# A long convolution and a per-sequence matrix in one kernel: the result of each head copied, stored and reloaded by halves

## The chip, the cores and the metric

The kernel runs on one core of one Trainium2 chip. A core has TensorE (PE, with its weight loads as PEld), VectorE (DVE), ScalarE (ACT), GpSimd (POOL) and SyncE (SP), which only issues transfers here; ACT issues transfers too. The metric is the device time of one execution in microseconds: three executions of the kernel before took 1251.84 us in the median (1251.38 to 1254.03).

## The reference

`x` is 128 sequences of 64 heads with 1024 steps, float32. First each head is convolved along its steps with a filter `K[h]` of length 1024 that is made from small parameters; what lies past a sequence's own length is masked, and the result is added to `x`. Then each sequence picks one of 16 matrices of 1024 by 1024 by its adapter number, and every row is multiplied with it and added.

```
K  = 2 * real(sum_n Ct[h,n] * exp(dtA[h,n] * l))            # 64 filters of 1024 taps
y  = irfft(rfft(x, 2048) * rfft(K, 2048))[..., :1024] + x * D[:, None]
x1 = x + y * (l < length[b])                                # first result
out = x1 + einsum('bsi,boi->bso', x1, weight[adapter[b]])   # second result
```

The lengths are drawn from 78 to 907, so 912 columns of the convolution suffice; the kernel reads the lengths on the device and then takes the branch of `width` 912 (`NARROW`).

## The kernel before

There are two stages. The **filter stage** handles the 64 heads one after the other; the **tile stage** gathers the 128 sequences by adapter into 69 tiles of two sequences and multiplies each with its matrix. The change lies in the filter stage.

**One head on TensorE.** The 128 sequences' rows of head h lie in `x_in[s]`, 128 partitions by 1024 steps, in a ring of four buffers (s = h % 4, `UNROLL`). `turn_head` transposes them in eight chunks of 128 into `turned_ps`. Products go on in two parts of float32r, high and low, for the sake of precision. `convolve` then multiplies the turned chunks `u_split` (stationary) with a Toeplitz strip of the filter `t_split` (moving) into `prod_ps`, three times: high by high, high by low, low by high. `prod_ps` has two buffers of two banks of 512 columns. Each of the three sums runs over m = 0 to 6 (chunks), and for each m over the two halves of the columns (0 to 511 and 512 to 911): 11 matmuls, 33 in all, and one small matmul (L1127) for the last 16 columns. In program order TensorE does `turn_head(h+1)` and then `convolve(h)`.

**The other engines, for head h.** ACT: `high_parts(h)` (two small copies into `t_tail` and one of the strip into `t_split`, L499 and L500; it waits until the product of head h-2 is finished, `conv_done`), then `store_x1(h-2)` (waits for `x1_done` and issues the store, L510), then `rows_high(h)` (L479). DVE: `low_parts(h)` (L808, L810 and, through `rows_low`, L795, L797), then `take(h-1)` (L911), and after it, in some heads, a step of something else (`between`). `take` copies the product over the old rows in `x_in[s]` wherever the step lies within the sequence's length (`reach`); it waits for `conv_done` of its head. POOL: `copy_tail` (L395) copies 32 columns of the rows four times for the last chunk.

**The ring of rows.** ACT stores `x_in[s]` as x1 of head h to DRAM. SP waits for that store (`x_stored[s]`) and then loads the rows of head h+4 into the same buffer (`load_rows`, L267); `turn_head(h+4)` waits for `x_loaded[s]`, and so does `copy_tail`. SP's order is one list: for each head `load_strip(h)` (L263, waits for `strip_used`, which DVE sends after the low part of head h-2's strip), the wait for the store of head h-4, `load_rows(h)`, and, behind some heads, one transfer of 256 KB of a weight matrix (`load_quarter`, L251).

**What runs beside it.** The filters are made in five groups; the last steps of the factors for 48 heads run as `between` on DVE (one for each of heads 2 to 9, 128 by 1536) and on POOL (L422, L425; each waits for `t_low` of a certain head and stands ahead of the `copy_tail` of head 5 and 6 in POOL's list). The first matrix is loaded into `raw` in four pieces of four quarters, and DVE turns and splits one piece in four heads: `turn` (L928 and L930) after the first of them, `high` (L934) after the second, `low` (L938) after the third. This happens in heads 20 to 35 for the first matrix, in heads 40 to 47 for two pieces of the second matrix, and one `turn` each follows head 48 and head 60.

**Between the stages.** After the last head's store ACT reads four numbers of a table (L544), waits for the four `x_stored` and issues the loads of the first tiles (L550); TensorE does 84 idle transposes in the meantime.

Of the kernel before, what the change touches and what calls it, by code (L numbers as in the profile page):

```python
# [13 lines left out]
P = 128  # L14
# [3 lines left out]
CH = L // P  # L18
# [40 lines left out]
def cond_resid_kernel(nc, x, length, adapter, log_dt, c_in, log_a_real, a_imag, d_in, weight, out):  # L59
# [4 lines left out]
    with ExitStack() as ctx:  # L64
# [128 lines left out]
        x_loaded = [sem(f"x_loaded{i}") for i in range(UNROLL)]  # L193
        x_stored = [sem(f"x_stored{i}") for i in range(UNROLL)]
# [7 lines left out]
        t_low = sem("t_low")  # L202
        conv_done = sem("conv_done")
        reach_ready = sem("reach_ready")
        x1_done = sem("x1_done")
# [25 lines left out]
        DECAY_AT = 7  # L231
        STARTS_AT, TILES_AT = 12, 14
# [13 lines left out]
        def _(sp):  # L246
# [18 lines left out]
            def load_rows(h, s):  # L265
                rows_of_head = x[:, h, :] if isinstance(h, int) else x[:, bass.ds(h, 1), :].rearrange("b o l -> b (o l)")
                sp.dma_start(x_in[s][:, :], rows_of_head).then_inc(x_loaded[s], 16)  # L267

            def load_heads(it, first=0, end=UNROLL):
                for s in range(first, end):  # L270
                    h = it * UNROLL + s
                    load_strip(h, s)

                    sp.wait_ge(x_stored[s], it * 16)
                    load_rows(h, s)

            with nc.allow_non_contiguous_dma(reason="rows of 1 to 4 KB, and small parameters"):
# [7 lines left out]
                for s in range(UNROLL):  # L285
                    load_rows(s, s)
# [17 lines left out]
                load_piece(0, 0)  # L304
# [3 lines left out]
                first_its = GH // UNROLL  # L308
                load_heads(1)
                for s in range(UNROLL):  # L310
                    load_heads(2, s, s + 1)
                    load_quarter(0, 1, s)
                for s in range(UNROLL):
                    load_heads(first_its - 1, s, s + 1)
                    load_quarter(0, 2, s)
                    if s >= 2:
                        store_filters(s)

                sp.wait_ge(k_stored[2], 16)
                for s in range(UNROLL):  # L320
                    load_heads(first_its, s, s + 1)
                    load_quarter(0, PIECES - 1, s)
                    if s == 1:
                        store_filters(4)
                for g in (3, 4):
                    sp.wait_ge(k_stored[g], 16)
                with sp.Fori(first_its + 1, NEXT_WEIGHT) as it:
                    load_heads(it)
# [21 lines left out]
        def _(pool):  # L350
# [38 lines left out]
            def copy_tail(it, s):  # L389

                pool.wait_ge(x_loaded[s], it * 16 + 16)
# [62 lines left out]
        def _(act):  # L454
# [47 lines left out]
            def store_x1(it, s):  # L502
                h = it * UNROLL + s
                act.wait_ge(x1_done, h + 1 + FREE)
# [3 lines left out]
                dst = places[:, :, c, t, :] if isinstance(h, int) else places[  # L508
                    :, :, bass.ds(c, 1), bass.ds(t, 1), :].rearrange("b q c t l -> b q (c t l)")
                act.dma_start(dst, x_in[s][:, :].rearrange("b (q l) -> b q l", q=4)).then_inc(x_stored[s], 16)  # L510

            with nc.allow_non_contiguous_dma(reason="rows of 1 to 4 KB"):
                first_its = GH // UNROLL
                for h in range(GH):
                    it, s = h // UNROLL, h % UNROLL
                    high_parts(it, s)
                    if h >= 2:
                        store_x1((h - 2) // UNROLL, (h - 2) % UNROLL)
# [8 lines left out]
                    if h == DECAY_AT:  # L527
                        decay(PARTS[LAST], 2 * LAST + 2)
                with act.Fori(first_its, H // UNROLL) as it:
# [4 lines left out]
                for s in (2, 3):  # L534
                    store_x1(H // UNROLL - 1, s)
# [44 lines left out]
                for s in range(UNROLL):  # L580
                    act.wait_ge(x_stored[s], 16 * H // UNROLL)
# [37 lines left out]
        def _(dve):  # L619
# [285 lines left out]

            def take(it, s, width):
# [4 lines left out]
                V.copy_predicated(x_in[s][:, 0:width], reach[:, 0:width], prod_ps[:, s % BUFS, 0:width]  # L911
# [384 lines left out]
```

## Time and profile before

| what | value |
|---|---|
| median of three executions | 1251.84 us |
| the profiled execution's own time | 1243.52 us |
| its span, first to last instruction | 1241.7 us |
| mean granted clock of TensorE | 0.993 |
| PE, DVE, ACT, POOL busy | 95%, 68%, 25%, 18% |
| chain that ended last | PE 87%, transfers 7%, DVE 2%, "issue" 2%, ACT 1%, POOL 1% |
| PE in `convolve` (L1112) | 2115 matmuls, 359.6 us |
| PE in the tile stage (L1248) | 3312 matmuls, 752.4 us |

The filter stage runs to about 465 us, the tile stage from 477 to 1229.5 us. Busy time of PE is that of pipelined matmuls whose ends are modelled. The chain that ended last is followed back from the last instruction to what released each step. The rows that a reader needs are in their own section below.

### The profile page before, as it was taken

Reading aid. Unit: us, or ns where it says so; the run is one execution under the profiler, and the core shown is the slowest. Engines: PE = TensorE matmul, PEld = TensorE weight load, DVE = VectorE, ACT = ScalarE, POOL = GpSimd, SP = SyncE. Lnnn points to the kernel's source line nnn. Section 1 sums busy time; section 2 is a strip of 40 time slices with the busy share of each in tenths; the row PEclk is TensorE's granted clock in tenths of the full one; section 3 lists DMA queues with packets and bytes.
Section 4 is the critical chain, followed back from the end, with each engine's and each line's share of the span. In section 5 each row is a group of like instructions: output and inputs, shape, how many; then the busy total and the mean of one; then the engine's idle time right before and its main releaser. Section 6 shows DMA issues by size and latency. Waiting matters only on the chain.

```text
span 1241.7 us, 23100 instructions
## 1 busy us (share of the span) xinstructions
PE 1184.5 (95%) x6242; PEld 1041.4 (84%) x6243; DVE 843.1 (68%) x821; ACT 315.7 (25%) x423; POOL 225.2 (18%) x169
## 2 busy tenths in 40 slices
PE   2789999999999999999999999999999999999996
PEld 1788999999999997888888888888888888888884
DVE  7777768886886665998746685644649839929620
ACT  2453333333333331211111111111111211111110
POOL 3220000000000001222222222122222323222210
PEclk9989999999999999999999999999999999999998
DMA  2669888889888858998757776665747948958522
GB/s 73 189 202 261 232 279 262 266 258 267 264 266 270 257 171 192 210 214 213 203 126 186 195 190 172 166 163 126 187 127 185 220 118 195 204 134 186 135 69 45
DMA packets 154827, 238.39 MB, mean 192 GB/s; under 512 B 14114, under 2 KB 112546, under 8 KB 154786
## 3 DMA queue, kind: packets, MB, share of 16 engines
q1 hardware_dynamic: 90882, 134.61, 42.6%
q10 hardware_dynamic: 63904, 103.31, 28.6%
q8 instruction: 17, 0.28, 0.1%
q14 instruction: 24, 0.20, 0.1%
HBM read 170.46 MB, written 70.03 MB: 194 GB/s over the span
## 4 chain that ended last, share of the span: by engine, by line
PE 87%; DMA 7%; DVE 2%; issue 2%; ACT 1%; POOL 1%; ACTq 0%; SPq 0%; POOLq 0%; DVEq 0%
PE prod_ps L1248 61%; PE prod_ps L1112 21%; PE turned_ps L1070 4%; DMA x_dram<-x_in 4%; DMA x_in<-in_x_dram 2%; ACT t_split L500 0%; PE turned_ps L1095 0%; DMA strip<-kpad_dram 0%; DVE x_in L911 0%; POOL x_tail L395 0%; DMA xn<-x_dram 0%; POOL big L422 0%; POOL big L425 0%; PE prod_ps L1127 0%; ACTq L544 0%
## 5 line engine op out<-in xcount | busy, mean ns | idle before, releaser
L1248 PE MATMUL prod_ps<-wt,u_split 128*128 x3312 | 752.4, 390 | 2.7 <-ACT u_split L561 2.7
L1248 PEld LDWEIGHTS prod_ps<-wt,u_split 128*128 128x128 f32 x3312 | 622.6, 188 | 132.3 <-issue 3.0
L1112 PE MATMUL prod_ps<-t_split,u_split 128*128 128x400 f32 (+6 forms) x2115 | 359.6, 328 | 8.3 <-ACT t_split L500 8.3
L1112 PEld LDWEIGHTS prod_ps<-t_split,u_split 128*128 128x128 f32 x2115 | 342.7, 191 | 17.4 <-DVE route L830 8.4
L436 POOL TENSOR_TENSOR u_split<-plain,u_split 128x1024 fp32r<-128x1024 f32 x69 | 181.4, 2628 | 578.1 <-ACT u_split L561 578.1
L568 ACT COPY res<-prod_ps 128x1024 f32<-128x1024 f32 x69 | 70.1, 1015 | 586.0 <-PE prod_ps L1248 541.1
L1008 DVE STREAM_TRANSPOSE plain<-xn 128x1024 f32<-128x1024 f32 x69 | 84.7, 1228 | 189.4 <-POOL u_split L436 180.1
L938 DVE TENSOR_TENSOR wt<-raw,wt 128x2048 f32 (+1 forms) x64 | 177.1, 2768 | 9.0 <-DVE wt L934 9.0
L930 DVE STREAM_TRANSPOSE raw<-raw 128x2048 f32<-128x2048 f32 x64 | 147.9, 2312 | 2.2
L911 DVE COPY_PREDICATED x_in<-reach,prod_ps 128x912 f32<-128x912 int32 x64 | 78.6, 1228 | 77.3 <-PE prod_ps L1127 76.4
L934 DVE CAST wt<-raw 128x2048 f32 (+1 forms) x64 | 84.1, 1313 | 39.6 <-issue 39.1
L395 POOL COPY x_tail<-x_in 128x128 f32<-128x128 f32 x64 | 24.3, 380 | 371.7 <-DMA x_in<-in_x_dram 363.8
L1070 PE MATMUL turned_ps<-ident,x_in 128*128 128x128 f32 x449 | 64.7, 285 | 24.0 <-issue 8.3
L561 ACT CAST u_split<-plain 128x1024 fp32r<-128x1024 f32 x69 | 72.7, 1053 | 50.7 <-DVE plain L1008 50.7
L810 DVE TENSOR_TENSOR t_split<-strip,t_split 128x1024 fp32r<-128x1024 f32 x64 | 78.5, 1227 | 0.8
L479 ACT CAST u_split<-turned_ps 128x1024 fp32r<-128x1024 f32 x64 | 65.0, 1015 | 51.1 <-issue 32.1
L499 ACT CAST t_tail<-strip 32x16 fp32r<-32x16 f32 x128 | 25.8, 201 | 200.3 <-PE prod_ps L1127 195.0
L1070 PEld LDWEIGHTS turned_ps<-ident,x_in 128*128 128x128 f32 x449 | 49.2, 143 | 24.7 <-issue 9.6
L797 DVE TENSOR_TENSOR u_split<-turned_ps,u_split 128x896 fp32r<-128x896 f32 x63 | 68.8, 1092 | 0.8
L500 ACT CAST t_split<-strip 128x1024 fp32r<-128x1024 f32 x64 | 67.2, 1049 | 0.7
L928 DVE SCALAR_TENSOR_TENSOR raw<-eye,quad_mask,raw 128x256 f32<-128x256 f32 x64 | 51.9, 810 | 2.0 <-DMA raw<-in_L_cond_weight_dram 2.0
L795 DVE TENSOR_TENSOR u_split<-turned_ps,u_split 32x128 fp32r<-32x128 f32 x63 | 18.2, 289 | 16.3 <-ACT u_split L479 11.1
(175 smaller groups left out, 201.0 us busy)
## 6 DMA issues: line engine op xcount, KB each, us to landing
raw<-in_L_cond_weight_dram SPq DMA_DIRECT2D x256, 256.0 KB, 5.5
xn<-x_dram ACTq DMA_DIRECT2D x138, 256.0 KB, 2.8
out_dram<-res ACTq DMA_DIRECT2D x138, 256.0 KB
x_in<-in_x_dram SPq DMA_DIRECT2D x64, 512.0 KB, 4.5
strip<-kpad_dram SPq DMA_DIRECT2D x64, 512.0 KB, 4.8
x_dram<-x_in ACTq DMA_DIRECT2D x64, 512.0 KB, 5.2
kpad_dram<-kmat SPq DMA_DIRECT2D x3, 64.0 KB, 3.9
kpad_dram<-kmat SPq DMA_DIRECT2D x1, 48.0 KB, 6.5
```

The source lines that it names most:

```text
L436: nc.gpsimd.tensor_tensor(low, plain[:, :], high, ALU.subtract).then_inc(tile_low, 1)
L561: nc.scalar.copy(u_split[s][:, 0, :, :].rearrange("p c b -> p (c b)"), plain[:, :]).then_inc(tile_high, 1)
L568: nc.scalar.copy(res[s][:, :], prod_ps[:, s, :]).then_inc(out_copied, 1)
L810: V.tensor_tensor(t[:, 1, :], strip[s % BUFS][:, ::-1], t[:, 0, :], ALU.subtract).then_inc(t_low, 1)
L911: V.copy_predicated(x_in[s][:, 0:width], reach[:, 0:width], prod_ps[:, s % BUFS, 0:width]).then_inc(x1_done, 1)
L930: V.transpose(rp, rp).then_inc(w_turned, 1)
L934: V.tensor_copy(hi, rp).then_inc(w_high, 1)
L938: V.tensor_tensor(lo, rp, hi, ALU.subtract).then_inc(w_ready, 1)
L1008: V.transpose(plain[:, :].rearrange("p (c o r) -> p o c r", c=CH, r=32), xn[s][:, :].rearrange("p (o c r) -> p o c r", c=CH, r=32)).then_i ...
L1070: ins = T.matmul(dst[:, P * c:P * c + P], lhs, ident[:, :], is_transpose=True, start=(c % 4 == 0), stop=(c % 4 == 3), skip_group_check=True)
L1112: ins = T.matmul(acc[:, lo:hi], u[:, lhs, m, :], t[:, rhs, lo - P * m:hi - P * m], start=(m == 0 and (lhs, rhs) == (0, 0)), stop=last, ski ...
L1248: ins = T.matmul(prod_ps[:, s, HALF * half:HALF * half + HALF], u_split[s][:, lhs, c, :], wt[:, bass.ds(at_buf + at_w, HALF)], start=(c == ...
```

## The change

Each head's result is treated in two halves of 512 steps. `x_loaded` and `x_stored` become two semaphores for each buffer. SP loads the rows by two transfers of 256 KB, each behind the store of its own half. `turn_head` waits for the second half only ahead of its fifth chunk, and `copy_tail` waits for the second half. In `convolve` the high by high sum goes through the first half's columns and then the second's; then come high by low and low by high of the first half (`first_half_done`), and then the same two of the second half. DVE has a new `take_first` ahead of `take`; `take` copies the columns from 512 on. ACT issues the store of the first half of head h-1 behind `rows_high(h)`, and that of the second half of head h-2 where it issued the whole store before. Ahead of `convolve(h)` TensorE also waits for `x1_first_done` of head h-2. Before the tile stage ACT waits for eight `x_stored` instead of four.

The quarters of the first weight are loaded one behind each of heads 6 to 21. Before, the first piece (four quarters) came ahead of the second group of filters, and the other twelve behind heads 8 to 19. The stores of the filter groups stay behind heads 14, 15 and 17, and the waits for them ahead of heads 16 and 20.

```diff
+            def load_rows(h, s, half):
+                part = slice(HALF * half, HALF * half + HALF)
...
+                sp.dma_start(x_in[s][:, part], rows_of_head[:, part]).then_inc(x_loaded[s][half], 16)
...
                     load_strip(h, s)
-                    sp.wait_ge(x_stored[s], it * 16)
-                    load_rows(h, s)
+                    for half in range(2):
+                        sp.wait_ge(x_stored[s][half], it * 16)
+                        load_rows(h, s, half)
...
-                load_piece(0, 0)
                 store_filters(1)
...
+                for h in range(UNROLL, NEXT_WEIGHT * UNROLL):
...
+                    load_heads(h // UNROLL, h % UNROLL, h % UNROLL + 1)
+                    quarter = h - FIRST_QUARTER
+                    if 0 <= quarter < 4 * PIECES:
+                        load_quarter(0, quarter // 4, quarter % 4)
...
-            def store_x1(it, s):
+            def store_x1(it, s, half):
                 h = it * UNROLL + s
-                act.wait_ge(x1_done, h + 1 + FREE)
+                act.wait_ge(x1_done if half else x1_first_done, h + 1 + (FREE if half else 0))
...
                         high_parts(it, s)
-                        store_x1(it if s >= 2 else it - 1, (s - 2) % UNROLL)
+                        store_x1(it if s >= 2 else it - 1, (s - 2) % UNROLL, 1)
                         rows_high(s, it * UNROLL + s)
+                        store_x1(it if s >= 1 else it - 1, (s - 1) % UNROLL, 0)
...
+            def take_first(it, s):
+                h = it * UNROLL + s
+                dve.wait_ge(first_half_done, h + 1)
+                V.nop(nofuse=True)
+                V.copy_predicated(x_in[s][:, 0:HALF], reach[:, 0:HALF], prod_ps[:, s % BUFS, 0:HALF]
+                                  ).then_inc(x1_first_done, 1)
...
-                V.copy_predicated(x_in[s][:, 0:width], reach[:, 0:width], prod_ps[:, s % BUFS, 0:width]
+                V.copy_predicated(x_in[s][:, HALF:width], reach[:, HALF:width], prod_ps[:, s % BUFS, HALF:width]
...
                             low_parts(it, s, width)
+                            take_first(it if s else it - 1, (s - 1) % UNROLL)
                             take(it if s else it - 1, (s - 1) % UNROLL, width)
...
-                products(0, 0)
+                for half in range(2):
+                    products(0, 0, half)
                 if between is not None:
                     between()
                 pe.wait_ge(t_low, h + 1)
-                products(0, 1)
+                products(0, 1, 0)
                 pe.wait_ge(u_low, h + 1 + FREE)
-                ins = products(1, 0)
+                products(1, 0, 0).then_inc(first_half_done, 1)
+                products(0, 1, 1)
+                ins = products(1, 0, 1)
```

## Rows read from the trace of the kernel before

**Rows 1.** The page's first part: busy time, share of the span, instructions.

```profile
PE 1184.5 (95%) x6242; PEld 1041.4 (84%) x6243; DVE 843.1 (68%) x821; ACT 315.7 (25%) x423; POOL 225.2 (18%) x169
```

**Rows 2.** Busy time of each engine by stretch, granted clock, DMA share, GB/s.

```profile
77.20:84.00 6.80, 5.40 (x18) 5.18 (x19) 3.97 (x5) 2.40 (x2) 1.64 (x2) 0.50 0.79 259
99.00:121.40 22.40, 19.54 (x152) 18.54 (x151) 17.33 (x35) 7.99 (x13) 1.82 (x3) 1.00 0.98 264
222.00:242.00 20.00, 18.48 (x123) 17.93 (x123) 15.77 (x18) 7.41 (x12) 0.91 (x4) 1.00 0.89 260
242.00:343.00 101.00, 100.77 (x673) 98.60 (x672) 80.70 (x91) 39.50 (x64) 4.53 (x15) 1.00 0.87 264
343.00:403.00 60.00, 58.39 (x389) 56.90 (x388) 43.58 (x53) 22.46 (x38) 2.73 (x10) 1.00 0.84 266
```

**Rows 3.** PE in order of time: start us, us, instruction, idle before and its releaser.

```profile
60.64 0.98 PE L1070 MATMUL turned_ps<-ident,x_in 128*128 128x128 f32 x7 [1.69 <-DMA x_in<-in_x_dram]
68.94 0.33 PE L1070 MATMUL turned_ps<-ident,x_tail 128*128 128x128 f32 x1 [0.65 <-POOL x_tail L395]
78.60 0.48 PE L1070 MATMUL turned_ps<-ident,x_tail 128*128 128x128 f32 x1 [3.15 <-POOL x_tail L395]
107.37 0.99 PE L1070 MATMUL turned_ps<-ident,x_in 128*128 128x128 f32 x7 [1.71 <-DMA x_in<-in_x_dram]
...
221.91 0.98 PE L1070 MATMUL turned_ps<-ident,x_in 128*128 128x128 f32 x7
229.49 0.98 PE L1070 MATMUL turned_ps<-ident,x_in 128*128 128x128 f32 x7 [1.14 <-DMA x_in<-in_x_dram]
...
248.90 0.98 PE L1070 MATMUL turned_ps<-ident,x_in 128*128 128x128 f32 x7
255.20 0.98 PE L1070 MATMUL turned_ps<-ident,x_in 128*128 128x128 f32 x7
```

**Rows 4.** DMA issues from 222 to 403 us: count, KB each, median us to landing.

```profile
x_in<-in_x_dram SPq DMA_DIRECT2D x28, 512.0 KB, 4.7
x_dram<-x_in ACTq DMA_DIRECT2D x28, 512.0 KB, 5.4
raw<-in_L_cond_weight_dram SPq DMA_DIRECT2D x14, 256.0 KB, 5.8
```

**Rows 5.** The same from 400 to 460 us.

```profile
x_in<-in_x_dram SPq DMA_DIRECT2D x8, 512.0 KB, 4.0
```

**Rows 6.** The same on the page, for the tile stage's loads.

```profile
xn<-x_dram ACTq DMA_DIRECT2D x138, 256.0 KB, 2.8
```

**Rows 7.** DVE and ACT in order of time, around heads 28 to 31.

```profile
237.15 0.47 DVE L928 SCALAR_TENSOR_TENSOR raw<-eye,quad_mask,raw 128x256 f32<-128x256 f32 x1
...
239.99 0.17 DVE L808 TENSOR_TENSOR t_tail<-strip,t_split 32x16 fp32r<-32x16 f32 x1
...
250.27 2.28 DVE L938 TENSOR_TENSOR wt<-raw,wt 128x2048 fp32r<-128x2048 f32 x1
...
252.59 0.17 DVE L808 TENSOR_TENSOR t_tail<-strip,t_split 32x16 fp32r<-32x16 f32 x1
...
255.46 1.23 DVE L911 COPY_PREDICATED x_in<-reach,prod_ps 128x912 f32<-128x912 int32 x1
255.47 0.41 ACT L499 CAST t_tail<-strip 32x16 fp32r<-32x16 f32 x2 [3.14 <-PE prod_ps L1127]
255.90 1.05 ACT L500 CAST t_split<-strip 128x1024 fp32r<-128x1024 f32 x1
...
257.09 0.55 ACTq L510 DMA_DIRECT2D x_dram<-x_in  x1
```

**Rows 8.** Groups by line and shape, DVE, 121 to 465 us: busy, mean ns.

```profile
L797 DVE TENSOR_TENSOR u_split<-turned_ps,u_split 128x896 fp32r<-128x896 f32 x52 | 56.8, 1092 | 0.7
L795 DVE TENSOR_TENSOR u_split<-turned_ps,u_split 32x128 fp32r<-32x128 f32 x52 | 15.0, 289 | 14.3 <-ACT u_split L479 10.5 <-DVE t_split L810 3.8
```

**Rows 9.** POOL in order of time, around head 4.

```profile
65.87 2.78 POOL L422 TENSOR_TENSOR big<-pars,steps_a 128x1536 f32<-128x1536 f32 x1 [4.15 <-DVE t_split L810]
```

More of the change, by code:

```diff
@@ L191, in cond_resid_kernel @@
         long_ready = sem("long_ready")
-        x_loaded = [sem(f"x_loaded{i}") for i in range(UNROLL)]
-        x_stored = [sem(f"x_stored{i}") for i in range(UNROLL)]
+        x_loaded = [[sem(f"x_loaded{i}_{half}") for half in range(2)] for i in range(UNROLL)]
+        x_stored = [[sem(f"x_stored{i}_{half}") for half in range(2)] for i in range(UNROLL)]
         strip_loaded = [sem(f"strip_loaded{i}") for i in range(BUFS)]
@@ L285, in _ @@
                 for s in range(UNROLL):
-                    load_rows(s, s)
+                    for half in range(2):
+                        load_rows(s, s, half)
                 sp.wait_ge(consts_ready, 1)
@@ L531, in _ @@
                         high_parts(it, s)
-                        store_x1(it if s >= 2 else it - 1, (s - 2) % UNROLL)
+                        store_x1(it if s >= 2 else it - 1, (s - 2) % UNROLL, 1)
                         rows_high(s, it * UNROLL + s)
-                for s in (2, 3):
-                    store_x1(H // UNROLL - 1, s)
+                        store_x1(it if s >= 1 else it - 1, (s - 1) % UNROLL, 0)
+                last_it = H // UNROLL - 1
+                store_x1(last_it, 2, 1)
+                for half in range(2):
+                    store_x1(last_it, 3, half)
                 act.sem_inc(out_copied, FREE)
@@ L580, in _ @@
                 for s in range(UNROLL):
-                    act.wait_ge(x_stored[s], 16 * H // UNROLL)
+                    for half in range(2):
+                        act.wait_ge(x_stored[s][half], 16 * H // UNROLL)
                 for t in range(BUFS):
@@ L1102, in convolve, with products @@
                 stacked = width < L and not (isinstance(h, int) and h == 0)
-                def products(lhs, rhs):
+                def products(lhs, rhs, half):
+                    end = min(HALF * half + HALF, width)
                     for m in range(CH - 1 if stacked else CH):
-                        for half in range(2):
-                            lo = max(P * m, HALF * half)
-                            hi = min(HALF * half + HALF, width)
-                            if lo >= hi:
-                                continue
-                            last = P * m + P >= hi and (lhs, rhs) == (1, 0)
-                            ins = T.matmul(acc[:, lo:hi], u[:, lhs, m, :], t[:, rhs, lo - P * m:hi - P * m],
-                                           start=(m == 0 and (lhs, rhs) == (0, 0)), stop=last, skip_group_check=True)
+                        lo = max(P * m, HALF * half)
+                        if lo >= end:
+                            continue
+                        last = P * m + P >= end and (lhs, rhs) == (1, 0)
+                        ins = T.matmul(acc[:, lo:end], u[:, lhs, m, :], t[:, rhs, lo - P * m:end - P * m],
+                                       start=(m == 0 and (lhs, rhs) == (0, 0)), stop=last, skip_group_check=True)
                     return ins
                 pe.wait_ge(x1_done, h - BUFS + 1 + FREE)
+                if not isinstance(h, int) or h >= BUFS:
+                    pe.wait_ge(x1_first_done, h - BUFS + 1)
                 pe.wait_ge(u_high, h + 1)
                 pe.wait_ge(t_high, h + 1)
-                products(0, 0)
+                for half in range(2):
+                    products(0, 0, half)
                 if between is not None:
```

52 lines of the change are left out of this document (24 added, 28 removed).

## The prediction

> **What bounds the kernel now.** I read the page's first part, then busy time by stretch, then TensorE in order of time, and last the transfers and DVE and ACT around one group of heads. PE is busy for 1184.5 of 1241.7 us [rows 1], so a change that adds no arithmetic and takes none away can gain only where PE stands idle. The tile stage has no such place that the change touches. In the filter stage a head takes 6.30 us from one `turn_head` to the next (248.90 to 255.20) [rows 3], and PE falls short of its window by 2.86 us in 99 to 121.4, and by 1.52, 0.23 and 1.61 us in the three stretches from 222 to 403 [rows 2]. From 121.4 to 222, and from 403 to the end of the stage, it is not idle at all. The idle times end with the rows' transfer (`x_in`): 1.71 us at 107.37, 1.14 us at 229.49 [rows 3], and others that are smaller. A wait costs a little more than it shows: from 221.91 to 229.49 are 7.58 us, 1.28 over the period, for an idle time of 1.14. With 0.14 us for each of three waits in the first stretch and some eight in the others, the ring of rows costs 2.86 + 0.4 = 3.3 us around heads 10 and 11, and 3.36 + 1.1 = 4.5 us in heads 28 to 55.
>
> Earlier there are pauses of another kind: 1.69 us for `x_in` at 60.64, then 0.65 and 3.15 us for `x_tail`, a copy on POOL [rows 3]. After the last of them the granted clock is 0.50, which is 1.2 GHz instead of 2.4, from 77.2 to 84.0 [rows 2].
>
> **Why the ring is late.** From the end of a head's product to the `turn_head` that needs the same buffer again are two periods, 12.60 us. The way is: DVE starts `take` 0.26 us after the next turn's start (255.46 against 255.20) and needs 1.23; ACT issues 0.40 later (257.09); the store lands after 5.4 and the load after 4.7 us, medians of the stretch with the waits [rows 3, 4, 7]. That is 0.26 + 1.23 + 0.40 + 5.4 + 4.7 = 11.99 us, 0.6 less than there is, so that each slower transfer shows up on PE.
>
> **What the halves change in it.** The parts of a `take` are not in the trace. Two DVE instructions that read the same kind of operand give a price by columns: 896 take 1092 ns and 128 take 289 [rows 8], 1.046 ns for each and 155 ns besides. For 912 columns 1.046 ns make 954, so that 276 ns of the 1230 are fixed; then 512 cost 0.81 and 400 cost 0.69 us, 1.50 together. The least is that the halves cost together what the whole costs, 1.23; the most that each costs as much as the whole, 2.46. As the fixed part of the nearest rows is smaller, and part of it can lie beside the next instruction, I take 1.40 (0.75 and 0.65).
>
> A load of 256 KB with 128 rows of 2 KB stands in the trace only in the tile stage: 2.8 us [rows 6]. The whole takes 4.0 where no weight is loaded [rows 5] and 4.7 where one is, so I put 2.8 + 0.7 = 3.5 us for half a load, and 5.4 - 1.2 = 4.2 for half a store. The other end is that a half lands no sooner than the whole; the weight's quarters, 256 KB too, even need 5.8 [rows 4].
>
> The second half's way is then 0.26 + 0.65 + 0.40 + 4.2 + 3.5 = 9.0 us, 3.6 less than there is. The first half's product is finished before the last two sums of the second half, so its store can be issued some 0.5 us before the head ends, and it is never the late one. POOL's `copy_tail` waits for the second half and gains the same. The waits around heads 10 and 11 (1.71 us the longest) go: 3.3 us. What is late next there is DVE, whose steps for the factors fill those heads, but only by tenths.
>
> The Trainium skill speaks against this part: "DMA: Bandwidth & Descriptors", section Bandwidth, asks for few large transfers and gives 2.0 us plus the bytes at 436 KB per us for one, so two halves pay the 2.0 twice. By its fit, an estimate since it is stated for another issuing queue, a half lands 0.6 us sooner than a whole, and the second half's way would be 10.8 us, still short of 12.6. The trace has 1.2 us between 4.0 and 2.8.
>
> **What the change adds, and who waits behind it.** TensorE: the same 33 matmuls of the same widths with as many weight loads, in another order. The short ones (128 and 144 columns) were each followed by a wide one or by the tail, and still are; I count nothing, either way. The two new waits ask for things that are long done.
>
> SP issues one more transfer per head in a list with idle time; a load of rows stands behind the head's strip as before. ACT issues one more store per head, and waits for it ahead of `high_parts(h+1)`; DVE's `low_parts(h+1)` waits behind that. This makes a ring of its own once DVE is late: `take_first` 0.75, ACT's registers and issue 0.95 (256.69 to 257.64), the copies of the strip 1.48 (255.47 to 256.95), `low_parts` 2.87 (252.59 to 255.46) [rows 7], with wake-ups about 6.2 us: just under the period of 6.30. As long as DVE is on time it costs nothing: the first half's copy then ends 0.8 us ahead of the head's end.
>
> In the heads with weight steps DVE is the longer way. After a `turn` (2.84 us, 237.15 to 239.99) a head needs 1.40 + 2.84 + 2.87 = 7.11 us, after a `low` (2.32 us, 250.27 to 252.59) 1.40 + 2.32 + 2.87 = 6.59 [rows 7]; the other two heads of the four take the 6.2 of the ring. Against 6.30 that is +0.81, +0.29, -0.1, -0.1: DVE falls behind by 0.9 us in each group of four. The whole `take` of 1.23 gave 6.94 and 6.42, and the other two heads won that back, as ACT did not wait for DVE's copy.
>
> The first `turn` brings the end of `take_first` to 0.26 + 0.65 + 2.84 + 2.87 + 0.75 = 7.4 us after the head's start, 1.1 late. The four groups of heads 20 to 35 end 3.9 late, heads 36 to 39 win back 0.4, the two groups to head 47 and the `turn` of head 48 make it 6.1. The ring of rows bears a `take_first` that ends about 3.9 us late (the 3.6 above plus 0.3). So about 2.2 us come back as waits in heads 40 to 50, of the 4.5 that go: a gain of 2.3. With the halves at 1.23 together nothing comes back (gain 4.5).
>
> The Trainium skill has a rule here as well: "VectorE: DVE Perf Modes", section on the TRN2 errata, counts 120 + columns cycles at 0.96 GHz for an operand from PSUM. By it a whole of 912 takes 1.08 us and each further instruction 0.125; the trace has 1.23 [rows 7] and the measurement decides. An addition of 0.125 instead of my 0.17 would leave about 1.5 us of waits instead of 2.2.
>
> **The early heads.** The first piece's 1 MB no longer goes ahead of head 4's rows, and the wait of 1.69 us at 60.64 ends. But the next turns wait for `x_tail`, whose copy stands behind POOL's two large steps; these wait for DVE (L422 starts at 65.87 on a `t_split`) [rows 3, 9], and DVE's list gets shorter only by the 0.5 us or so of a second half against a whole, less what `take_first` costs. I count 0.2 us; what PE saves at 60.64 it waits at 68.94. The quarters behind heads 6 to 21 load DMA as those behind heads 8 to 19 did, and the first `turn` comes at head 20, long after its piece: nothing.
>
> **Between the stages** the last `take` is 0.6 us shorter, and the store is a half; against that stand four more waits on ACT, which no row prices. I count half of the 0.6, 0.3 us (between nothing and 0.6).
>
> **Sum.** 3.3 + 2.3 + 0.2 + 0.3 = 6.1 us. The profiled execution took 1243.5 us and would take 1237.4; the median of the runs is 8.3 above that execution, and against it the forecast is 1251.84 - 6.1 = 1245.7 us.
>
> **Rivals.**
> 1. The early pauses change the clock. If PE's one longer pause ahead of 68.94 (some 2.5 us instead of 1.69 and 0.65) brings the clock down, the slow head lies in the time that PE waits at 78.60 anyway, and head 5 then runs at 2.4 GHz. At half clock 78.6 to 84.0 cost 2.7 us [rows 2]. Time 1243.0. For it: the pause is longer than the 1.69 us after which the clock stayed. Against: so did the 1.71 at 107.37.
> 2. The halves land no sooner than wholes. Then the second half's way is 0.26 + 0.65 + 0.40 + 5.4 + 4.7 = 11.4; the DMA share of 0.84 to 0.98 in the stretches with waits [rows 2] speaks for it. (The Trainium skill's rule on large transfers, in the page and section named above, points the same way.) DVE's lateness of 6.1 then finds 1.5 us of cover: 4.6 come back for the 4.5 that go, and around heads 10 and 11 half of 3.3 is left. Gain 2.1: 1249.7. Against: 2.8 us for just such a load.
> 3. Slower: DVE and ACT become the bound. The place is heads 20 to 48, the price that of the two copies. Each 0.1 us that both cost together adds about 0.3 us per group, in six groups. With 2.0 instead of 1.40 a group loses 2.7, and DVE ends 17.6 late; 13.7 come back as waits in place of 4.5, less 3.8 gained elsewhere: +5.4, or 1257.2. It decides against the change by over 2.5 us from about 1.85 for both. For it: nothing shows the price of a predicated copy's half; against: the two rows of other instructions.
> 4. The change doesn't do what it says in the heads from 28 on, because SP's list makes rows wait for a strip, which waits for DVE: the 4.5 us there stay, the rest (3.8) comes. 1248.0.
>
> **Chances and range.** Forecast 0.50 (1243.5 to 1248 its own range), rival 1 0.12, rival 2 0.18, rival 3 0.11, rival 4 0.09. A difference of 0.2%, 2.5 us, is about what can be told from none. Faster by more takes the forecast, rival 1, most of rival 4 and a small part of rival 2: 0.70; slower by more takes rival 3 and a little of 2: 0.12; the rest is 0.18. The range reaches from 1240.5 (rival 1 with all waits gone) to 1254 (rival 2 with dearer copies).
>
> **What would show it.** In the changed profile: no PE idle time for `x_in` at heads 10 and 11; two L911-like lines with 0.75 and 0.65 us; half a store near 4.2 and half a load near 3.5; PE idle in the stretch of heads 40 to 50 for `x_in`, about 2 us, and ACT's `t_tail` released by a DVE copy rather than by PE there; still a wait for `x_tail` near 78 us. The forecast is wrong if the copies' halves exceed 0.95 us each, if the half transfers stay above 4.7 us, or if a head without a wait is longer than 6.30 us on PE.

## The result, and the profile after

Four executions of the changed kernel took 1229.44 to 1234.81 us, 1233.2 in the median, against 1251.61 for four of the kernel before beside them; the ratio of the runs compared is 0.987 [0.983, 0.991]. The forecast was 1245.7 with 1240.5 as the low end: in these runs the change gains three times the 6.1 us forecast. Later sets of runs, on three chips, put the kernel before at 1246.4 to 1246.7 in the median (61 executions, 1238 to 1257) and the change at 1233.9 (six, 1231.4 to 1235.0), ratio 0.989 [0.986, 0.993]. One of the 61, that of 1257 us, counts as a slow execution; the other 60 end at 1254. So about 5 of the 18 us between the first medians belong to the first four executions of the kernel before, all of them above 1251; 12.5 to 13.5 us, twice the forecast, are the change.

The profiled execution took 1234.81 us (span 1233.1), 8.7 less than the profiled one before. First the page's first part, as [rows 1]: the work is the same, with 64 DVE instructions more.

```profile
PE 1183.1 (96%) x6242; PEld 1039.3 (84%) x6243; DVE 842.8 (68%) x885; ACT 309.6 (25%) x423; POOL 221.8 (18%) x169
```

Busy time by stretch, as [rows 2]: from, to and length, then PE, PEld, DVE, ACT and POOL busy, granted clock, DMA share and GB/s.

```profile
70.00:77.20 7.20, 7.20 (x40) 6.95 (x39) 5.76 (x8) 2.54 (x4) 3.02 (x2) 0.77 0.85 207
77.20:84.00 6.80, 6.80 (x47) 6.67 (x46) 6.19 (x8) 4.02 (x7) 0.29 (x1) 1.00 1.00 261
99.00:121.40 22.40, 22.40 (x198) 21.59 (x197) 18.48 (x44) 8.05 (x14) 0.89 (x3) 1.00 0.95 274
222.00:242.00 20.00, 19.63 (x129) 18.82 (x128) 16.72 (x22) 7.90 (x15) 0.88 (x3) 1.00 0.91 261
242.00:343.00 101.00, 98.97 (x656) 96.17 (x655) 78.06 (x106) 37.21 (x62) 6.23 (x16) 1.00 0.90 264
343.00:403.00 60.00, 59.92 (x398) 57.95 (x397) 42.47 (x60) 22.76 (x40) 2.87 (x10) 1.00 0.92 271
```

PE is full in 99 to 121.4, where 2.86 us were missing. In the three stretches from 222 to 403 it still misses 0.37, 2.03 and 0.08 us (1.52, 0.23 and 1.61 before): there the pair of profiles shows hardly a gain. PE in order of time shows where the 8.7 us lie, as [rows 3]:

```profile
64.64 0.98 PE L1087 MATMUL turned_ps<-ident,x_in 128*128 128x128 f32 x7
68.62 0.33 PE L1087 MATMUL turned_ps<-ident,x_tail 128*128 128x128 f32 x1 [2.99 <-POOL x_tail L394]
68.83 7.09 PE L1130 MATMUL prod_ps<-t_split,u_split 128*128 128x512 f32 x33
...
76.65 0.27 PE L1087 MATMUL turned_ps<-ident,x_tail 128*128 128x128 f32 x1
76.68 5.53 PE L1130 MATMUL prod_ps<-t_split,u_split 128*128 128x512 f32 x33
...
82.11 0.98 PE L1087 MATMUL turned_ps<-ident,x_in 128*128 128x128 f32 x7
...
100.98 0.98 PE L1087 MATMUL turned_ps<-ident,x_in 128*128 128x128 f32 x7
...
266.86 0.55 PE L1087 MATMUL turned_ps<-ident,x_in 128*128 128x128 f32 x3 [0.83 <-DMA x_in<-in_x_dram]
268.60 0.33 PE L1087 MATMUL turned_ps<-ident,x_tail 128*128 128x128 f32 x1 [1.19 <-POOL x_tail L394]
```

Of the three pauses for `x_in` and `x_tail` of [rows 3] between 60 and 79 us one is left. Behind it a product takes 7.09 us instead of 5.53, at half clock (69.8 to 73.2), and head 6 then finds its `x_tail` ready. The turn of head 7 starts at 82.11 instead of 86.61, that of head 12 at 114.88 instead of 122.79, that of head 63 at 444.92 instead of 453.24. So 4.5 us come ahead of head 7, 3.4 around heads 10 and 11, 0.3 in heads 17 to 63 and 0.3 in the tile stage.

Transfers from 222 to 403 us, as [rows 4]: a half lands about when a whole did (4.7 us for a load and 5.4 for a store).

```profile
x_in<-in_x_dram SPq DMA_DIRECT2D x57, 256.0 KB, 5.0
x_dram<-x_in ACTq DMA_DIRECT2D x57, 256.0 KB, 5.1
```

DVE's two copies, as groups of the page (busy time, mean ns of one), and what ended ACT's idle time ahead of `t_tail` in 222 to 403 us (us, times):

```profile
L918 DVE COPY_PREDICATED x_in<-reach,prod_ps 128x512 f32<-128x512 int32 x64 | 47.0, 734 | 3.8 <-PE prod_ps L1130 3.8
L926 DVE COPY_PREDICATED x_in<-reach,prod_ps 128x400 f32<-128x400 int32 x64 | 38.5, 602 | 31.7 <-PE prod_ps L1150 31.5
...
  DVE x_in L918: 55.8, 14
  PE prod_ps L1150: 38.7, 10
```

### The profile page after: what moved, and what is told of

Same layout as the page of the kernel before. It is cut to its first block, busy times and chain, and to the rows that moved or that the text cites. A ratio compares the mean times of both kernels' runs of the same rounds, so it can differ in the third digit from the quotient of the medians.

```text
span 1233.1 us, 23543 instructions
## 1 busy us (share of the span) xinstructions
PE 1183.1 (96%) x6242; PEld 1039.3 (84%) x6243; DVE 842.8 (68%) x885; ACT 309.6 (25%) x423; POOL 221.8 (18%) x169
## 4 chain that ended last, share of the span: by engine, by line
PE 82%; DVE 8%; DMA 4%; issue 3%; ACT 1%; ACTq 1%; POOL 1%; SPq 0%; DVEq 0%; POOLq 0%
PE prod_ps L1271 61%; PE prod_ps L1130 17%; PE turned_ps L1087 3%; DVE t_split L817 2%; DVE u_split L804 1%; DMA x_in<-in_x_dram 1%; DVE raw L945 1%; DMA x_dram<-x_in 1%; DVE x_in L918 1%; ACT t_split L499 1%; DVE wt L953 1%; ACTq L510 1%; DVE x_in L926 1%; DMA kpad_dram<-kmat 0%; DMA strip<-kpad_dram 0%
## 5 line engine op out<-in xcount | busy, mean ns | idle before, releaser
L953 DVE TENSOR_TENSOR wt<-raw,wt 128x2048 f32 (+1 forms) x64 | 179.7, 2807 | 9.0 <-DVE wt L949 9.0
L499 ACT CAST t_split<-strip 128x1024 fp32r<-128x1024 f32 x64 | 67.2, 1049 | 0.7
L926 DVE COPY_PREDICATED x_in<-reach,prod_ps 128x400 f32<-128x400 int32 x64 | 38.5, 602 | 31.7 <-PE prod_ps L1150 31.5
L918 DVE COPY_PREDICATED x_in<-reach,prod_ps 128x512 f32<-128x512 int32 x64 | 47.0, 734 | 3.8 <-PE prod_ps L1130 3.8
L943 DVE SCALAR_TENSOR_TENSOR raw<-eye,quad_mask,raw 128x256 f32<-128x256 f32 x64 | 49.4, 771 | 0.0
```

What stands on the lines that cost most here:

```text
L499: nc.scalar.copy(t_split[s % BUFS][:, 0, :], strip[s % BUFS][:, ::-1]).then_inc(t_high, 1)
L953: V.tensor_tensor(lo, rp, hi, ALU.subtract).then_inc(w_ready, 1)
```

## The experiments

A table first, worked out from PE in order of time in one profiled execution of each kernel. "Head 10" is the start of its turn. "Heads 17 to 63" is the time from one turn to the other less 46 periods of 6.295 us: what waits and half clock cost there (a head without a wait takes 6.30 us with the old order of TensorE's matmuls and 6.29 with the new, so these sums are good to some 0.5 us). "No overlap" means that no load of a buffer runs beside a store of it. The stretches are those with a granted clock of half (1.2 instead of 2.4 GHz) between 55 and 465 us, by their starts. Some of the profiled executions are long ones of their kernel: those of e1 and e11 were the longest of ten and of twelve, that of e10 the second longest of twelve, those of e5 and e6 the longest of six.

| kernel | rows' ring | head 10 | heads 17 to 63 | half clock from |
|---|---|---|---|---|
| before | whole | 107.37 | 4.8 | 77.2 |
| e1 before, again | whole | 110.32 | 12.4 | 61.4, 81.9, 170.6, 320.8 |
| e2 quarters only | whole | 102.47 | 10.7 | 67.2, 176.4 |
| e7 before, PE kept busy | whole | 102.86 | 6.7 | 378.7 |
| e10 whole store, half loads | no overlap | 101.62 | 15.1 | 69.9, 182.6, 315.7 |
| e11 half stores, whole load | no overlap | 104.58 | 18.9 | 68.0, 105.6, 252.3, 307.0, 426.4 |
| e3 halves only | halves | 108.55 | 1.8 | 63.4, 80.5 |
| the change; e12 | halves | 100.98; 101.12 | 4.5; 3.1 | 69.8; 70.0 |
| e4 old order on PE | halves | 99.95 | 3.2 | 67.5 |
| e8 both halves ahead | halves | 100.28 | 1.3 | 67.8 |
| e6 tail first | halves | 100.59 | 1.7 | none |
| e5 one copy | halves | 101.80 | 3.6 | 67.4, 186.9 |
| e9 one copy, tail first | halves | 101.00 | 4.0 | 173.7 |

**e1: the kernel before again.** No edit.

> The kernel before, unchanged, profiled once more. Its profiled execution took 1243.5 us, its timed ones 1251.6, so the change is worth 8.7 us against the one and 18.4 against the others. Theory A (the profiled execution was a lucky one): a new profile shows some 8 us more of PE idle time or half clock than the old one, most likely in the early pauses at 50 to 90 us, and a span near 1250. Theory B (the profiled execution is typical, and timed ones cost 8 us more outside the span): the new span is 1241 to 1243 again.

1250.79 us (1242 to 1253, ten executions), ratio 1.001 [0.999, 1.004] to the same kernel beside it. Its profiled execution is 9.8 us longer than the one that the prediction read. PE in order of time, with the longest wait for rows and the product behind it, and then its waits in 155 to 466 us (us, times, longest):

```profile
170.17 1.37 PE L1070 MATMUL turned_ps<-ident,x_in 128*128 128x128 f32 x7 [2.61 <-DMA x_in<-in_x_dram]
171.34 0.42 PE L1070 MATMUL turned_ps<-ident,x_tail 128*128 128x128 f32 x1
171.41 6.73 PE L1112 MATMUL prod_ps<-t_split,u_split 128*128 128x512 f32 x33
...
PE turned_ps L1070 <- DMA x_in<-in_x_dram: 7.6, 7, 2.6
```

The same waits in the profile that the prediction read:

```profile
PE turned_ps L1070 <- DMA x_in<-in_x_dram: 3.3, 6, 1.1
```

The kernel before has executions with much more waiting than the one profiled for the prediction: 7.6 us against 3.3 in the same stretch. Theory A holds, though more of the 9.8 us lies in heads 17 to 63 (7.6) than in the early pauses, which theory A named: head 7 starts 4.4 us later, and 2.2 of that are won back by head 17. And a wait costs more than it shows. After the 2.61 us the clock falls to half, the turn takes 1.37 instead of 0.98 us and the product 6.73 instead of 5.52. Early on the pauses were 4.61 us ahead of the turn of head 4 and 4.02 within that of head 6, both with half clock around them, and head 7 started at 91.01.

**e2, e3, e4: the parts alone.**

```diff
 # e2: the list of quarters as in the change, all else as before
+                    quarter = h - FIRST_QUARTER
+                    if 0 <= quarter < 4 * PIECES:
+                        load_quarter(0, quarter // 4, quarter % 4)
 # e3: halves as in the change, SP's list of quarters as before
+                load_piece(0, 0)
 # e4: the change, with PE's order as before
-                products(1, 0, 0).then_inc(first_half_done, 1)
-                products(0, 1, 1)
-                ins = products(1, 0, 1)
+                ins = products(1, 0)
```

> Only the first weight's quarters move to heads 6 to 21; rows are copied, stored and loaded whole. If the halves carry the gain (my sum: 5.6 of 6.1 us), this is within 2 us of before, with waits for x_in at heads 10, 11 and from 28 on as before, and only the wait near 60 us gone. If the quarters carry it (less traffic ahead of head 4's rows, and what follows for the clock), it gains over 6 us, and the early stretch to head 7 is some 4 us shorter.

> Only the halves, the quarters where they were. If the halves carry the gain: 8 us or more under before, no wait for x_in at heads 10 and 11. If both are needed: the difference to before plus that of e2 falls short of the whole 18.4 us.

> The change, but TensorE's matmuls in the old order, so that the first half ends only four matmuls (0.7 us) ahead of the second instead of 2.3 us. If the early start of the first half's copy and store shortens the ring, waits for x_in come back: 3 to 5 us over the change. If it does not matter because DVE is busy with the next head's low parts until then anyway (they end about 0.8 us ahead of the head's end in the trace), it is within 1 us of the change.

e2: 1243.96 us, ratio 1.000 [0.997, 1.002]. e3: 1237.94, ratio 0.992 [0.988, 0.996]. e4: 1231.75, ratio 0.990 [0.984, 0.996]. The halves carry most of the gain; the quarters alone show none that can be measured, though in the profile head 7 starts 3.8 us sooner (82.78): in that execution the ring loses more behind it (10.7 us). On top of the halves they are worth some 4 us (1237.9 against 1233.9; the intervals overlap), and the profiles place them early: without them head 4 waits 3.72 us for its rows and head 10 starts 7.6 us later. The order of the matmuls gives next to nothing: in the profiles a head without a wait takes 6.303 us in the old order (e4) and 6.287 in the new, about 1 us over all heads. One of e4's four executions took 1241.2 us, the other three 1230.8 to 1232.5.

**e5, e8: what in the halves does it?** e5 leaves DVE's copy whole, e8 takes the later need of the second half away.

```diff
 # e5
-                act.wait_ge(x1_done if half else x1_first_done, h + 1 + (FREE if half else 0))
+                act.wait_ge(x1_done, h + 1 + FREE)
-                V.copy_predicated(x_in[s][:, HALF:width], reach[:, HALF:width], prod_ps[:, s % BUFS, HALF:width]
+                V.copy_predicated(x_in[s][:, 0:width], reach[:, 0:width], prod_ps[:, s % BUFS, 0:width]
-                            take_first(it if s else it - 1, (s - 1) % UNROLL)
 # e8
-                    if c == CH // 2:
-                        pe.wait_ge(x_loaded[s][1], (round_ + 1) * 16)
-                pe.wait_ge(x_loaded[s][0], (round_ + 1) * 16)
+                for half in range(2):
+                    pe.wait_ge(x_loaded[s][half], (round_ + 1) * 16)
```

> The change, but DVE copies a head's result in one instruction again when the whole product is finished, and ACT issues both half stores behind it; loads and stores stay halves. Theory S (the ring is shortened by the second half's shorter copy, which ends 0.35 us sooner after the next turn's start than the whole one, 1.13 against 1.48 us, and by the later need of the second half): half of that goes, the slack at the fifth chunk falls from 1.12 to about 0.75 us in heads 24 to 51, some waits of 0.3 to 1 us come back there, and the time is 2 to 5 us above the change's. Rival P (the gain is that two transfers of a head overlap, one half stored while the other is loaded): no waits come back and the time is within 2 us of the change's.

> The change, but each turn waits for both halves of its rows ahead of the first chunk, not for the second one ahead of the fifth, 0.49 us later. Theory S (the ring has gained only about 0.35 us by the shorter copy and 0.49 by the later need; the halves together land no sooner than a whole): median slack falls from 1.12 to 0.63 us in heads 24 to 51, waits come back there, and the time is 2 to 5 us above the change's. Rival P (overlapping transfers give the gain): within 1.5 us of the change's.

1231.8 us (ratio 0.989 [0.986, 0.993]) and 1230.87 (0.989 [0.986, 0.992]). Theory S fell twice: neither the shorter copy nor the later need carries the gain. In e5 the median slack at the fifth chunk (the time by which the rows of the second half land ahead of the first transpose that needs them) even rose, from about 1.1 to about 1.8 us in heads 24 to 51, as its transfers land sooner than the change's (222 to 403 us):

```profile
x_in<-in_x_dram SPq DMA_DIRECT2D x58, 256.0 KB, 4.0
x_dram<-x_in ACTq DMA_DIRECT2D x57, 256.0 KB, 4.1
```

With the copy in one piece ACT is released by PE for all 29 heads of that stretch (the change: 10), and no turn waits after head 23: each period is 6.29 us.

```profile
  PE prod_ps L1135: 74.0, 29
```

What e5 loses it loses in one place, PE in order of time around head 22. Two waits of 1.38 and 0.72 us make the period 10.28 us, 3.99 too long; the other 1.9 us are the half clock behind them.

```profile
185.88 0.55 PE L1074 MATMUL turned_ps<-ident,x_in 128*128 128x128 f32 x3 [1.38 <-DMA x_in<-in_x_dram]
187.14 0.47 PE L1074 MATMUL turned_ps<-ident,x_tail 128*128 128x128 f32 x1 [0.72 <-POOL x_tail L392]
187.26 6.94 PE L1117 MATMUL prod_ps<-t_split,u_split 128*128 128x512 f32 x33
```

**e10, e11: is it the overlap of store and load?** Both from e5, one copy. In e10 the store is whole and the loads are halves, in e11 the stores are halves and the load is whole, so that no load of a buffer runs beside its store.

```diff
 # e10
-                    for half in range(2):
-                        sp.wait_ge(x_stored[s][half], it * 16)
-                        load_rows(h, s, half)
+                    sp.wait_ge(x_stored[s][1], it * 16)
+                    for half in range(2):
+                        load_rows(h, s, half)
 # e11
-                        load_rows(h, s, half)
+                    load_rows(h, s, 1)
```

> One copy, one whole store, and behind it two half loads. Theory O (the ring is shorter because one half is loaded while the other is stored): the store needs 5.5 to 6 us again and both loads stand behind it, the slack at the fifth chunk in heads 24 to 51 falls from 1.83 to about 1.0 us, waits come back, and the time is 3 to 7 us above that with half stores and half loads (1231.8). Rival T (two transfers in flight get more of the DMA engines than one): the half loads keep most of it, within 2 us.

> One copy, two half stores, and behind both one whole load. Theory O: the load needs about 4.7 us behind the second store's 5.5, the slack at the first chunk in heads 24 to 51 is about 0.9 us, waits come back, and the time is 3 to 7 us above that with half stores and half loads. Rival T: the two stores in flight keep the gain, within 2 us.

1241.62 us (1237.5 to 1250.5), ratio 0.9972 [0.9949, 0.9995]; and 1247.38 (1241.7 to 1256.2), ratio 1.000 [0.998, 1.003]. The times are those of theory O and beyond, 9.8 and 15.6 us above e5 where 3 to 7 were expected: about a quarter of the gain is left in e10 and nothing in e11, and the scatter of the kernel before is back. In e11 the two stores in flight alone do nothing. PE's waits in 155 to 466 us, e11 first, then e10, the change and e5:

```profile
PE turned_ps L1072 <- DMA x_in<-in_x_dram: 10.8, 8, 2.2
PE turned_ps L1072 <- POOL x_tail L390: 1.8, 2, 1.3
```

```profile
PE turned_ps L1068 <- DMA x_in<-in_x_dram: 8.1, 9, 2.1
```

```profile
PE turned_ps L1087 <- DMA x_in<-in_x_dram: 1.2, 2, 0.8
PE turned_ps L1087 <- POOL x_tail L394: 1.2, 1, 1.2
```

```profile
PE turned_ps L1074 <- DMA x_in<-in_x_dram: 1.4, 1, 1.4
PE turned_ps L1074 <- POOL x_tail L392: 0.7, 1, 0.7
```

Two stretches of e11 with nothing but half clock, in the same columns as above:

```profile
252.30:255.70 3.40, 3.05 (x10) 2.94 (x11) 2.91 (x5) 1.02 (x1) 0.29 (x1) 0.51 0.95 292
307.00:310.40 3.40, 3.40 (x13) 3.29 (x13) 1.38 (x2) 1.01 (x1) 0.30 (x1) 0.50 1.08 334
```

The way that theory O gave is not shown, though. It expected the slack to fall to 1.0 us in e10 and 0.9 in e11. Measured in heads 24 to 51, the rows land about 1.5 us ahead of the chunk that waits for them in both (1.1 in the change), and yet both wait: the medians don't tell these kernels apart. The overlap is short as well: in e5 the second half's load is issued 0.7 us behind the first's (median of heads 17 to 59), in e10 0.4. And besides the missing overlap each of the two kernels has larger transfers than e5 on one side. A kernel with half stores and half loads, in which both loads wait for both stores, was not tried. So the runs show that it takes halves on both sides; that the overlap is the reason is not shown.

Nor are the waits all single slow transfers. There are some that take far longer than the median, up to 10.5 us in e1 and 9.2 in e10, and e5 and e9, with one place of waiting each around heads 20 to 22, have one of 8.5 and one of 9.7. But in e11 none takes more than 7.3 us, and the longest of the change takes 7.2. Why half transfers on both sides make the waits rarer stays open.

**e7: what is the half clock worth?** The kernel before, with idle transposes where PE pauses early on.

```diff
+            def keep_busy(s, h, n):
+                pe.wait_ge(u_low, h - BUFS + 1 + FREE)
+                for _ in range(n):
+                    T.matmul(turned_ps[:, s % BUFS, 0:P], ident[:, :], ident[:, :], is_transpose=True,
+                             start=True, stop=True, skip_group_check=True)
...
+                    if s == 3:
+                        keep_busy(0, 4, 10)
...
+                        if s < 2:
+                            keep_busy(s + 1, it * UNROLL + s + 1, 6 + 14 * s)
```

> The kernel before, with 10, 6 and 20 idle transposes of 0.14 us on TensorE ahead of the turns of heads 4, 5 and 6, where it waits 1.69, 0.65 and 3.15 us in the profile: 5.0 us of work in 5.5 us of waits. Theory C (the half clock comes with the pauses and is a part of their price): no stretch at half clock between 60 and 90 us, head 7's turn starts 2 to 3 us sooner than the 86.6 of the profile before (91.0 in a second profile of the same kernel), and the time is 1 to 4 us under that of the kernel before. Rival N (the half clock has another cause, or the slow head lies in time that is waited for anyway): the stretch stays or the time does not fall; where the waits are shorter than the transposes, it rises by up to 3 us.

1239.99 us, ratio 0.996 [0.994, 0.999]: some 5 us less for 36 idle transposes more. PE in order of time, behind the last of them:

```profile
74.06 2.40 PE L1077 MATMUL turned_ps<-ident 128*128 128x128 f32 x20
76.30 0.93 PE L1070 MATMUL turned_ps<-ident,x_in 128*128 128x128 f32 x7
78.42 0.33 PE L1070 MATMUL turned_ps<-ident,x_tail 128*128 128x128 f32 x1 [1.20 <-POOL x_tail L395]
78.53 5.52 PE L1118 MATMUL prod_ps<-t_split,u_split 128*128 128x512 f32 x33
83.96 0.98 PE L1070 MATMUL turned_ps<-ident,x_in 128*128 128x128 f32 x7
```

The product behind the wait runs at full clock, 5.52 us; there is no half clock between 55 and 370 us, and head 7 starts at 83.96, against 86.61 and 91.01. So the half clock is a part of the price of those pauses. The ring of rows still waits as in the other kernels that store and load it whole (6.7 us in heads 17 to 63).

**e6, e9: the last early pause.** POOL copies the rows of head 5 for the last chunk ahead of the first of its two large steps, and those of head 6 ahead of the second, in the change (e6) and in e5 (e9).

```diff
             copy_tail(1, 0)
+            copy_tail(1, 1)
             pool.wait_ge(t_low, 5)
...
-            copy_tail(1, 1)
+            copy_tail(1, 2)
             pool.wait_ge(t_low, 6)
```

> The change, with POOL's copies of heads 5 and 6 for the last chunk ahead of its two large steps instead of behind them. The wait for x_tail at 68.6 us (2.99 us in the change's profile) ends. Theory C (a pause costs its idle time and a stretch at half clock behind it): the half-clock stretch at 69.8 to 73.2 goes too, and the time falls by 3 to 4.5 us, to about 1229. Rival D (those heads are paced by DVE's steps for the factors anyway): another wait, for u_low or for the large steps themselves, takes the place, and the time stays within 1.5 us.

> The kernel with one copy and half transfers (the experiment e5 of this study), and POOL's copies of heads 5 and 6 for the last chunk ahead of its two large steps. Theory: the two gains are of different places and add up. No turn after head 24 waits, as in that experiment (each of its periods from there is 6.29 us), and no stretch at half clock follows head 5; head 7 starts 3 us or more ahead of 82.9 us, but heads 7 to 9 give a part of it back, paced by POOL's and DVE's steps. 1227 to 1229 us. Rival: those heads are bound by the steps for the factors, head 10 starts at 100.5 or later, and the time is that of the better of the two, 1230 to 1232.

1230.39 us (1228.8 to 1231.8), and 1232.41 (1229.8 to 1239.1). The pause of 2.99 us and the half clock behind it are gone, and head 7 starts 3.9 us sooner, at 78.26. But head 10 starts at 100.59 against 100.98: new waits of 0.5 to 1.3 us for rows and `x_tail` in heads 6 to 8 take it back. Rival D was nearer: something else holds those heads. In e9, too, the time is close to the 1230 to 1232 us of the rival, and head 10 starts at 101.00. DVE, which has the steps for the factors there, is busy for 26.4 of the 28 us from 62 to 90; that it is the bound was not tried. Neither kernel, nor e4, e5 or e8, differs from the change by more than its executions scatter.

**e12: the change again.**

> The change itself, once more. Theory: most of the spread of the kernel before (1239 to 1254 us) is waits for rows in the heads from 10 on, each with a stretch at half clock behind some of them, and these the change has taken away, so its executions lie within 6 us, 1229 to 1235, and the offset of 8.3 us between the profiled execution and the median, which the forecast kept, is gone. Rival: the spread has another cause, and the change's executions scatter by 10 us or more too.

1233.88 us, 1231.4 to 1235.0 in six executions, as the theory had it. The ten executions of the change lie within 5.6 us, 60 of the kernel before within 16, and the change's profiled execution (1233.86) now lies at the median. That the waits make up most of the spread is what the profiles of e1, e10 and e11 suggest; the executions that were only timed have no profile.

## Why the prediction was wrong

**The step that failed most: the offset.** The sum was made against the profiled execution, and the 8.3 us between it and the median were carried over unchanged, as if the change could not touch them. For the profiled execution 1237.4 us were forecast and 1234.8 measured, 2.6 off. For the median it is 12.5 off: these 2.6, the 8.3, and 1.6 because the change's profiled execution lies above its own median. The offset is no constant. By the 61 later executions the profiled one lies only some 3 us below the median, so 5 of the 8.3 belong to the first set; and with the change no offset is left (e12). e1 shows what it can be made of: its profiled execution, at 1253.3 us as long as that first set, has the same waits for rows and for `x_tail`, longer and more of them, with half clock around the longer ones. What the change removes, it removes from the longer executions too, and there it is more.

That the sum for the profiled execution is only 2.6 us off is in part luck: the early heads gave 4.3 us more than forecast, and heads 28 to 55 gave 2.1 less.

**A wait costs more than it shows: 0.14 us each.** That was read from one wait of 1.14 us after which the clock stayed. After 2.61 us it was 1.7 us (e1, periods of 9.05 and 7.88 us instead of 6.30), after 2.10 us 1.9 (e5). The forecast kept the clock out of its sum. The Trainium skill, "TensorE: Matmul & The Clock Gate", in the part on the HAM clock gate, says that TensorE falls back to half clock when it stands idle, and that the number of slow matmuls differs between runs of one kernel; the traces agree (one stretch at half clock in one execution of the kernel before, four in another).

**The early heads: 0.2 forecast, 4.5 measured.** The step said that what PE saves at 60.64 it waits at 68.94. It waits there, 2.99 us instead of 0.65; but the third pause, 3.15 us at 78.60, and the half clock at 77.2 to 84.0 [rows 2, 3] went. As the wait of head 4 is gone, PE ends the product of head 3 at 64.8 us instead of 67.5, and POOL's second large step, which waits for DVE, begins 1.3 us sooner (72.72 against 74.01); the one stretch at half clock now falls into the product of head 4, and the turn of head 6 no longer comes before its `x_tail`. That is rival 1's mechanism, which was priced at 2.7 us and given 0.12.

**The size of the halves' transfers: 3.5 and 4.2 us forecast, 5.0 and 5.1 measured.** This is the one of the prediction's own signs of being wrong that came. Rival 2's premise was right: the load of the tile stage [rows 6] was no measure for a transfer here, where the DMA share is 0.90 to 0.92. But rival 2's time (1249.7) is as wrong. Its way, like the forecast's, adds up medians for one half, and by medians the halves win little; what the runs showed in its place is that half stores and half loads together make the waits rare, whatever the medians are (e5 and e8 against e10 and e11). The Trainium skill's rule of few large transfers ("DMA: Bandwidth & Descriptors", section Bandwidth) is one on the cost of a transfer. The traces agree with it, as a half takes about as long as a whole, but splitting paid all the same, and the measurement decides. One sum of the prediction is off beside this: with each of the two transfers 0.6 us sooner, a way of 11.4 us comes to 10.2 and not to 10.8; neither the forecast nor a chance hangs on it.

**Heads 28 to 55: a gain of 2.3 forecast.** The pair of profiles shows 0.2 from the turn of head 27 to that of head 55 (180.90 and 180.68 us). There the 4.5 us of the kernel before are gone, but 4.6 come back and not 2.2, as rival 2 had it; 3.7 of them lie in heads 31 to 35, and 0.9 in heads 48 and 49, of the heads 40 to 50 that were named. Over more executions the gain is larger: heads 17 to 63 lose 4.8 to 12.4 us in four profiles with the whole ring as it was (before, e1, e2, e7), 1.3 to 4.5 in six with copies by halves. That the waits come back through DVE's and ACT's lateness is only in part borne out. DVE's first copy releases ACT in 14 of 29 heads, as forecast, and e5, whose DVE is not late, has no wait after head 23; but e5's transfers also land 1 us sooner, and the runs don't separate the two. The copies take 0.73 + 0.60 = 1.34 us (1.40 forecast). Rival 3 falls with the same 1.34 us. By an estimate from the Trainium skill's count in "VectorE: DVE Perf Modes", section on the TRN2 errata, they would take 0.66 and 0.54 us; the measured ones are a tenth longer, and the measurement decides.

**Heads 10 and 11: 3.3 forecast, 3.4 measured.** No wait is left there, and the turn of head 12 follows without one. **Between the stages**: 0.3 forecast, 0.0 measured from head 63's turn to the first tile. Rival 4 did not come: in heads 17 to 59 the first half's load starts right behind the strip in 12 heads (the whole load in 2 before), but none of these turns waits for its rows.

## What to carry to other kernels

A profile is one execution. If the runs scatter (here by 1.3%) and the profiled one lies at the low end, the difference to the median is no constant to add: look at what the longer executions wait for, and ask whether the change removes it. Where a buffer is stored and then loaded again, both can be done by halves; it paid here although a half of the change landed about as late as a whole, and it took both, as half loads alone kept a quarter of the gain and half stores alone nothing. Price a pause of TensorE with the slow matmuls behind it, not by its idle time alone.

## What the runs showed of the hardware

Pauses in the middle of a dense stage brought TensorE's clock to half: products of 5.52 us took 6.73 (e1, behind 2.61 us), 6.94 (e5, behind 1.38 and 0.72), 7.09 (the change, behind 2.99) and 8.17 (e1, behind 4.02). After the waits of 1.69 and 1.71 us of [rows 3] and those of 1.42 and 1.20 us in e7 it stayed. Work without use in a pause, 36 transposes, made the kernel before some 5 us faster (e7). In the change a transfer of 256 KB landed in about the time of one of 512 KB before (5.0 and 5.1 us against 4.7 and 5.4), not in half of it, while the DMA share was 0.90 to 0.92; with the copy in one piece (e5) it took 4.0 and 4.1 us.
